# A matrix-memory cell kernel: the transposes of x move from TensorE to VectorE and DMA

### What does this kernel compute?

```python
x = x + 0.5 * ffn(layernorm(x))
x = x + cell(layernorm(x))        # changed stage: 8 sequences of 1024 rows, 8 heads
x = x + 0.5 * ffn(layernorm(x))

def cell(x):
    q, k, v, o = x @ Wq.T, x @ Wk.T, x @ Wv.T, x @ Wog.T
    i, f = 15 * tanh((x @ Wi.T + bi) / 15), 15 * tanh((x @ Wf.T + bf) / 15)
    for t in range(S):                       # per head
        m_new = max(f[t] + m, i[t])
        C = exp(f[t] + m - m_new) * C + exp(i[t] - m_new) * outer(k[t], v[t])
        n = exp(f[t] + m - m_new) * n + exp(i[t] - m_new) * k[t]
        h[t] = (q[t] @ C) / (max(abs(q[t] @ n), exp(-m_new)) + 1e-6)
        m = m_new
    return (sigmoid(o) * (layernorm(h) * ln_w + ln_b)) @ Wout.T
```

### What was edited?

From the step for rows 3 on, x is no longer turned by TensorE. SP moves the normalised rows in 32x32 squares with 16 DMA transfers per step into half of the output buffer, and two VectorE transposes turn the squares in place and write them back over `x_ln`; ScalarE and VectorE then read `xt_hi` and `xt_lo`'s source from there instead of PSUM. For this, statistics and normalisation of x run one step further ahead (n+3), in the second half of the step. The residual is loaded into the other half of the output buffer, added in place, and its load waits for the store. GpSimd adds the mask for the second head group (VectorE did), and ScalarE copies `cols` out of PSUM (VectorE did).

```diff
# SP
+            def move_squares(n):
+                sp.wait_ge(S["xn_done"], n.count(2, 2))
+                for a in range(P // SQ):
+                    for b in range(P // SQ):
+                        sp.dma_start(squares[b * SQ:(b + 1) * SQ, :, a], squares_of[n.parity][a * SQ:(a + 1) * SQ, :, b])\
+                            .then_inc(S["squares_moved"], 16)
...
                 sp.dma_start(part(n, dst), y_out[:, :, :]).then_inc(stored, 16)
+                if third:
+                    move_squares(n + 3)
                 if res:
+                    sp.wait_ge(stored, n.count(16, 16))
                     load_res(n + 1)
# GpSimd
+            def second_exponents(n, first=False):
+                pool.wait_ge(S["d_wide_loaded"], n.count(16, 16))
+                if not first:
+                    pool.wait_ge(S["a_done"], n.count(4))
+                nc.gpsimd.tensor_tensor(wt[:, 1]..., d_wide[:, HG:2 * HG]..., mask..., ALU.add).then_inc(S["e_second_done"], 1)
...
                     spread(n, 1)
+                    second_exponents(n + 1)
                     for c in range(2):
                         out_gate(n + 1, c, last=not ln_ahead)
# ScalarE
+            def turn_from_squares(n):
+                act.wait_ge(S["og_mm"], n.count(2))
+                for b in range(2):
+                    act.wait_ge(S["turned"], n.count(2, b + 1))
+                    nc.scalar.activation(xt_hi[:, 2 * b:2 * b + 2], xf[n.parity][:, 2 * b:2 * b + 2], ACT.Copy)\
+                        .then_inc(S["xt_hi_done"], 1)
...
             def e_cols(n):
+                act.wait_ge(S["rows_turned"], n.count(1, 1))
+                nc.scalar.activation(cols[:, n.parity], gb[:, 256:256 + 2 * ROWS]..., ACT.Copy).then_inc(S["cols_done"], 1)
# VectorE
+            def turn_squares(n):
+                dve.wait_ge(S["squares_moved"], (n + -3).count(MOVES, MOVES))
+                for b in range(2):
+                    ks = slice(2 * b, 2 * b + 2)
+                    nc.vector.transpose(xf[n.parity][:, ks].rearrange("p k (j t) -> p k j t", j=2), by_k[:, ks]).then_inc(S["turned"], 1)
...
-                exponents(n, 1)
                 attend(n, 0, 0)
-                if ln_ahead:
+                if first:
                     x_stats(n + 2)
...
                 attend(n, 1, 0)
-                if ln_ahead:
+                if first:
                     x_norm(n + 2)
+                elif ln_ahead:
+                    turn_squares(n + 2)
                 normalise(n, 0)
-                cols_evac(n + 1)
...
+                if third:
+                    x_stats(n + 3)
                 normalise(n, 1)
+                if third:
+                    x_moments(n + 3)
                 h_statistics(n, 1)
                 hot_evac(n, 0)
...
+                if third:
+                    x_norm(n + 3)
                 residual(n, 1)
# TensorE
                 scores(n, 1, 1)
-                if ln_ahead:
+                if first:
                     turn(n + 2)
                 if ahead:
                     pe.wait_ge(S["og_tanh_done"], f.count(2, 1))
                     v_proj(f, 1)
```

More of the change, by code:

```diff
@@ L622, in mlstm_phase @@
         x_ln = this.x[:, :, :].rearrange("p (u c) d -> p u c d", u=2)
-        x_res, y_out = weights["out_buffer"][:, 0:2], weights["out_buffer"][:, 2:4]
+        y_out, moved = weights["out_buffer"][:, 0:2], weights["out_buffer"][:, 2:4]
+        SQ = 32
+        squares = moved.rearrange("p j (k a i) -> p (j k) a i", a=P // SQ, i=SQ)
+        by_k = moved.rearrange("p j (k t) -> p k j t", k=KD)
+        squares_of = [x_ln[:, u].rearrange("p j (k a i) -> p (j k) a i", a=P // SQ, i=SQ) for u in range(2)]
+        xf = [x_ln[:, u].rearrange("p j d -> p (j d)").rearrange("p (k t) -> p k t", k=KD) for u in range(2)]
+        MOVES = 16 * (P // SQ) ** 2
         xt_hi, xt_lo = sb("xt_hi", [P, KD, TOK], F32R), sb("xt_lo", [P, KD, TOK], F32R)
@@ L666, in mlstm_phase @@
             hot_mm hot_hi_done hot_lo_done y_mm y_done res_loaded
-            q_written k_written q_stacked k_stacked"""
+            q_written k_written q_stacked k_stacked squares_moved e_second_done"""
         S = {k: sem(k) for k in names.split()}
@@ L684, in steps @@
             front(At(0, 0))
-            step(At(0, 0), True, True)
+            step(At(0, 0), True, True, True, True)
             with eng.Fori(0, NS // 2 - 2) as pair:
                 for u in (1, 2):
[L688 to L691, removed]
+                    step(At(pair, u), True, True, True, False)
+            step(At(0, NS - 3), True, True, False, False)
+            step(At(0, NS - 2), True, False, False, False)
+            step(At(0, NS - 1), False, False, False, False)
         @block.sync
@@ L701, in load_res @@
             def load_res(n):
-                sp.dma_start(x_res[:, :, :], part(n, src)).then_inc(S["res_loaded"], 16)
+                sp.dma_start(y_out[:, :, :], part(n, src)).then_inc(S["res_loaded"], 16)
             def write_parts(n, split, parts, scratch, written):
@@ L723, in read_both, with spread_d @@
                 read_stack(n, (0, 0, 1), q_stack, q_scratch, "q_written", "q_stacked")
-            def spread_d(n):
+            def spread_d(n, front=False):
                 sp.wait_ge(S["chain"], n.count(CHAIN, D_SUMMED))
@@ L731, in spread_d, with step @@
                                  d_scratch.rearrange("(g j) t -> j g t", j=HG)[j].partition_broadcast(DK)).then_inc(S["e_d_loaded"], 16)
+                if not front:
+                    sp.wait_ge(S["e_second_done"], n.count(1))
                 sp.dma_start(d_wide[:, :, :].rearrange("p h t -> p (h t)"), d_scratch.rearrange("h t -> (h t)").partition_broadcast(P))\
                     .then_inc(S["d_wide_loaded"], 16)
-            def step(n, res, ln):
+            def move_squares(n):
[4 more added lines that the diff above has]
+                            .then_inc(S["squares_moved"], 16)
+            def step(n, res, ln, third):
                 if res:
@@ L741, in step @@
                 if ln:
-                    sp.wait_ge(S["turned"], (n + 1).count(2, 2))
-                    load_ln(n + 3)
+                    sp.wait_ge(S["xt_lo_done"], (n + 2).count(2, 2))
+                    load_ln(n + 4)
                 sp.wait_ge(S["y_done"], n.count(2, 2))
                 sp.dma_start(part(n, dst), y_out[:, :, :]).then_inc(stored, 16)
+                if third:
+                    move_squares(n + 3)
                 if res:
+                    sp.wait_ge(stored, n.count(16, 16))
                     load_res(n + 1)
@@ L753, in _ @@
             write_both(At(0, 0))
-            spread_d(At(0, 0))
+            spread_d(At(0, 0), front=True)
             read_both(At(0, 0))
+            sp.wait_ge(S["turned"], 4)
+            load_ln(At(0, 3))
             with sp.Fori(0, NS // 2 - 2) as pair:
                 for u in range(2):
-                    step(At(pair, u), True, True)
+                    step(At(pair, u), True, True, True)
             for n in range(NS - 4, NS):
                 if n == NS - 2:
-                    sp.wait_ge(S["turned"], 2 * NS)
+                    sp.wait_ge(S["xt_lo_done"], 2 * NS)
                     sp.wait_ge(stored, 16 * (NS - 2))
                     following.load(sp, next_view)
-                step(At(0, n), n + 1 < NS, n + 3 < NS)
+                step(At(0, n), n + 1 < NS, n + 4 < NS, n + 3 < NS)
         @block.gpsimd
@@ L785, in out_gate @@
                 if last and c == 0:
-                    pool.wait_ge(S["e_done"], n.count(2, 2))
+                    pool.wait_ge(S["e_done"], n.count(1, 1))
                 pool.wait_ge(S["og_done"], n.count(2, c + 1))
@@ L810, in h_rstd_of, with step @@
                 nc.gpsimd.tensor_tensor(h_rstd[:, :], h_veps[:, :], minus_half[:, 0:1], ALU.pow).then_inc(S["h_rstd_done"], 1)
+            def second_exponents(n, first=False):
+                pool.wait_ge(S["d_wide_loaded"], n.count(16, 16))
+                if not first:
+                    pool.wait_ge(S["a_done"], n.count(4))
+                nc.gpsimd.tensor_tensor(wt[:, 1].rearrange("p j c t -> p (j c) t"),
+                                        d_wide[:, HG:2 * HG].rearrange("p j (c t) -> p (j c) t", c=2),
+                                        mask[:, :].unsqueeze(1).broadcast_to([P, 2 * HG, C]), ALU.add).then_inc(S["e_second_done"], 1)
             def front(n):
+                second_exponents(n, first=True)
                 out_gate(n, 0, first=True)
                 out_gate(n, 1, first=True)
-            def step(n, ahead, ln_ahead):
-                if ln_ahead:
+            def step(n, ahead, ln_ahead, third, first):
+                if first:
                     x_rstd(n + 2)
@@ L820, in step @@
                 h_rstd_of(n, 0)
+                if third:
+                    x_rstd(n + 3)
                 if not ahead:
@@ L883, in e_cols @@
             def e_cols(n):
+                act.wait_ge(S["rows_turned"], n.count(1, 1))
```

(42 more changed lines are left out.)

### What does the profiler show before the change?

How to read it: one execution, slowest core, us unless ns; L and a number is a source line. 1 busy time by engine, 2 the same in 40 slices (tenths; PEclk the granted TensorE clock), 3 DMA queues, 4 the chain that set the end, 5 groups by cost and what they waited for, 6 DMA issues and landing times. The chain is left out here.

```text
span 2035.0 us, 36748 instructions
## 1 busy us (share of the span) xinstructions
PE 1980.6 (97%) x11520; PEld 1681.7 (83%) x11520; DVE 1678.0 (82%) x3301; ACT 1229.3 (60%) x2444; POOL 585.2 (29%) x655
## 2 busy tenths in 40 slices
PE   6999999997999999999999999999997999999998
PEld 4788888886988888888988888888885777777777
DVE  7888888875888888888888888888887888888875
ACT  5878888784544444453544444444543877778776
POOL 3212222201242424242433434242423221222210
PEclk9999999999999999999999999999997999999999
DMA  4544444444555565656464655656563244444431
GB/s 165 119 104 122 115 115 122 103 112 142 160 168 179 151 186 155 183 159 178 151 176 153 172 169 156 185 153 184 157 188 112 83 104 104 116 113 121 103 83 63
DMA packets 339136, 284.00 MB, mean 140 GB/s; under 512 B 246960, under 2 KB 255680, under 8 KB 327184
## 3 DMA queue, kind: packets, MB, share of 16 engines
q1 hardware_dynamic: 333584, 273.55, 47.7%
q10 hardware_dynamic: 5328, 9.52, 1.5%
q0 software_dynamic: 176, 0.34, 0.0%
HBM read 169.83 MB, written 84.15 MB: 125 GB/s over the span
## 5 line engine op out<-in xcount | busy, mean ns | idle before, releaser
L455 DVE TENSOR_TENSOR ffn_h_lo<-ffn_hb,ffn_h_hi 128x512 fp32r<-128x512 f32 x512 | 351.1, 686 | 87.8 <-ACT ffn_h_hi L360 76.1
L356 ACT ACTIVATE ffn_hb<-ffn_hb,w_b 128x512 f32<-128x512 f32 x512 | 336.7, 658 | 70.1 <-PE ffn_hb L496 60.5
L360 ACT ACTIVATE ffn_h_hi<-ffn_hb 128x512 fp32r<-128x512 f32 x512 | 307.0, 600 | 16.2
L897 ACT ACTIVATE cell_wt<-cell_wt,cell_cols 128x128 f32<-128x128 f32 x512 | 159.5, 392 | 27.3 <-DVE cell_wt L1070 27.3
L301 POOL TENSOR_TENSOR ffn_veps<-ffn_mv,ln_eps 128x4 f32<-128x4 f32 x30 | 6.1, 204 | 581.7 <-DVE ffn_mv L385 581.7
L802 POOL TENSOR_TENSOR cell_state_bd<-cell_state,w_head_mask 128x260 f32<-128x260 f32 x126 | 76.8, 631 | 294.3 <-DVE cell_state L1109 261.8
L1264 PE MATMUL cell_wb<-vo_hi,cell_xt_hi 128*128 128x512 f32 x384 | 158.0, 412 | 0.8 <-ACT cell_og L877 0.7
L1266 PE MATMUL cell_wb<-vo_lo,cell_xt_hi 128*128 128x512 f32 x384 | 150.9, 393 | 0.0
L1265 PE MATMUL cell_wb<-vo_hi,cell_xt_lo 128*128 128x512 f32 x384 | 150.0, 391 | 0.0
L1264 PE MATMUL cell_wb<-cell_xt_hi,qk_hi 128*128 128x256 f32 x512 | 143.0, 279 | 0.0
L1266 PE MATMUL cell_wb<-cell_xt_lo,qk_hi 128*128 128x256 f32 x512 | 142.7, 279 | 0.0
(11 more groups left out here) (198 smaller groups left out, 5860.9 us busy)
## 6 DMA issues: line engine op xcount, KB each, us to landing
cell_d_wide<-cell_d_scratch SPq DMA_DIRECT2D x32, 1024.0 KB, 5.3
ffn_moved<-ffn_xn SPq DMA_DIRECT2D x448, 64.0 KB, 2.3
cell_k_stack<-cell_k_scratch SPq DMA_DIRECT2D x96, 256.0 KB, 6.0
cell_q_stack<-cell_q_scratch SPq DMA_DIRECT2D x96, 256.0 KB, 8.2
x_after_ffn<-out_buffer SPq DMA_DIRECT2D x16, 1024.0 KB, 3.8
x_first<-x_after_ffn SPq DMA_DIRECT2D x32, 512.0 KB, 9.2
out_buffer<-x_after_ffn SPq DMA_DIRECT2D x32, 512.0 KB, 4.1
cell_q_scratch<-cell_q_parts SPq DMA_DIRECT2D x32, 512.0 KB, 2.8
```

Of the source, the lines that this page charges most:

```text
L356: nc.scalar.activation(bank[:, :], bank[:, :], ACT.Gelu_apprx_tanh, bias=b1[:, j:j + 1]).then_inc(gelu_done, 1)
L360: nc.scalar.activation(h_hi[:, j % RING], bank[:, :], ACT.Copy).then_inc(h_hi_done, 1)
L455: nc.vector.tensor_tensor(h_lo[:, j % RING], h_bank[j % RING][:, :], as_f32(h_hi[:, j % RING]), ALU.subtract)\
L897: last = nc.scalar.activation(wt[:, g, j, c], wt[:, g, j, c], ACT.Exp, bias=cols[:, n.parity, c, r:r + 1])
```

### How fast was the old version?

| what | before |
|---|---|
| median of 3 runs | 2035.34 us (2033.99 to 2035.82) |
| profiled execution: own time, span | 2036.78 us, 2035.0 us |
| granted TensorE clock over the span | 0.99 |
| PE busy, share of the span | 1980.6 us, 97% |
| DVE busy | 1678.0 us, 82% |
| ACT busy | 1229.3 us, 60% |
| POOL busy | 585.2 us, 29% |
| from 600 to 1500 us (inside the cell): PE, DVE, ACT, POOL busy | 900.0, 775.5, 415.4, 326.2 us |
| same stretch: mean busy share of the DMA engines | 0.57 |

### Faster or slower?

The kernel now needs 9.9% more time.

| what | before | after |
|---|---|---|
| median | 2035.58 us (2033.99 to 2035.89) | 2235.07 us (2233.27 to 2239.48) |
| ratio, 95% interval | | 1.0985 (1.0966 to 1.1004) |
| span of the profiled execution | 2035.0 us | 2233.4 us |
| PE busy, share of the span | 97% | 92% |
| granted TensorE clock over the span | 0.99 | 0.964 |

The kernel is 199 us slower. That is 6.9 us for each of the 29 changed steps.

What follows compares the result with a forecast made beforehand. TensorE was taken to bound the cell, with VectorE close behind. New waits of 0.7 us a step against 0.4 us gained gave 29 x 0.3 = 9 us slower: 2044 us, range 2016 to 2060 us.

Steps and rivals of the forecast that it cites:

- The step that failed: SP's sixteen moves per step: said to issue where SP waits anyway and land in time, so given no cost.
- the statistics that moved: VectorE's 1.27 us statistics of x, moved from the step's start to just ahead of the second normalisation, delaying hot_lo.
- The gain: Eight transposes (0.81 us) leave TensorE in 29 steps; the output gate's tanh limits the gain to about 0.4 us each.
- The new waits: TensorE's waits on VectorE's delayed chain, hot_lo and xt_lo, put at 0.7 us a step.
- hot_lo's part: The subtraction behind the second normalisation: about 1.2 us later in one step, 0.5 us in the other; 0.76 us slack used up.
- xt_lo's part: VectorE's xt_lo before the next gates: same delay as hot_lo, now also reading SBUF while GpSimd adds masks.

### Why was the prediction wrong?

The direction was right and the size was not: 2044 us with a range up to 2060 us was forecast, 2235.07 us was measured. The direction says little for the working, as most of the loss came from two things that it gave no price.

**The step that failed** is the sentence that the sixteen moves per step "are issued by SP in a stretch where it waits anyway, and should land in time"; it put their cost at nothing. This is the main cause of the outcome. Each move holds SP for 0.61 us, 10.5 us for the sixteen with the gaps between them, and they stand between the store of one step and the writes of q and k of the next. SP's long wait, up to 16.4 us a step before the change, lies ahead of that store, where the moves cannot use it; after the store no wait of SP was longer than 3.4 us. The q stack therefore comes late, the first scores wait for it by 2.4 us a step (the mean from 600 to 1500 us), and in the step shown the clock falls behind the wait. Put on the kernel before, with nothing beside them but the residual added in place and its load moved behind the store, the moves cost 225 us. Left out of the changed kernel, or issued behind the reads of the stacks, or packed into four transfers with the same bytes, they cost nothing that can be seen beside the rest: 2161.33, 2160.65 and 2156.87 us. So the traffic was not the trouble. The landing was late as well, as VectorE waited for it by 1.2 us a step, but it did not make the loss: on the kernel before, no engine but SP waited for the moves to land.

The price stood in the trace of the kernel before. Its feed-forward stages issue the same kind of move, 64 KB in 128-byte runs, and each held SP for 0.63 us (minimum, median and maximum in ns in this row):

```profile
L263 SPq DMA_DIRECT2D ffn_moved<-ffn_xn x448: 585/629/1185, 52.5 to 1980.3; - x150
```

Sixteen times that is 10 us, in a step of 33 us.

The Trainium skill, "DMA: Bandwidth & Descriptors", section "Issuing engines are not separate DMA queues", says that the time an engine's sequencer spends on starting a transfer is usually small relative to the transfer. The trace differs here: 0.61 us held against 2.0 us to landing, and the sixteen holds add up while the landings overlap.

**A second step was left out altogether**: the normalisation of x for step n+3 had moved ahead of the last residual of step n, for which TensorE waits before it projects k. The prediction priced the statistics that moved and not this. With the moves issued last the kernel still took 2160.65 us, 126 us over before, and TensorE waited for that residual 2.0 us in every step. With the normalisation also put behind the residual it took 2062.25 us, 98 us less. With half of the masks back on VectorE instead, and the order left as changed, it took 2092.72 us, 68 us less. Both runs shorten the same wait, so the two figures overlap and do not add. The wait was that long because the normalisation takes 2.9 us beside GpSimd and not 1.0 us, and q_d ahead of it 2.3 us and not 1.2 us. TensorE's clock also halves behind this wait in some steps: over the span it was 0.97 with the wait and 0.99 in both runs that shortened it.

The Trainium skill, "SBUF — State Buffer", section "Who interferes with whom", says that a VectorE instruction with both inputs in SBUF contends with GpSimd's reads, and that `tensor_scalar` can contend in its two-port modes, while one with at most one SBUF input outside those modes doesn't. The trace agrees: q_d has two SBUF inputs and went from 1.17 to 2.26 us when GpSimd's instruction beside it grew from 1.29 to 2.39 us, the normalisation, a `tensor_scalar`, went from 1.00 to 2.92 us, and the residual, one of whose inputs is in PSUM, took 0.68 us beside the same work of GpSimd. No run shows the normalisation without GpSimd's output gates in its new place, so that part of the cause is read from the rows and not tested by itself.

**The two costs do not add.** The moves cost 225 us on the kernel before, the rest of the change costs 126 us without them, and together they cost 199 us. In the changed kernel TensorE waits for the residual only 2.1 us in all from 600 to 1500 us, and with the moves left out 47.6 us: while the q stack comes last, the residual is there in time. This is why leaving out the main cause gave back only 74 us. Why the moves cost 25 us more on the kernel before than the whole change does is not settled.

**The steps behind the small forecast** held in kind, and one of them in size. With the moves issued last and the normalisation behind the residual the kernel is 27 us slower than before, or 0.9 us a step; the forecast for these terms was 9 us, or 0.3 us. The gain was sized well: the transposes' removal was said to be worth about 0.4 us a step, because the gate's tanh comes next, and TensorE's way from the last scores to the second half of v fell by 0.45 us, with 0.2 us of wait on the tanh in it. The new waits, put at 0.7 us a step, are the term that was mis-sized: the way to the product that needs hot_lo grew by 0.15 us in one step and 0.88 us in the next, and the way from there to the gates that need xt_lo by 0.69 us in every step. That is about 1.2 us a step in the steps from 900 to 1150 us. Less the gain it makes 0.75 of the 0.9 us; the rest lies elsewhere in the step. hot_lo's part fits the prediction, which had hot_lo late by 1.2 us in one step and 0.5 us in the other, with 0.36 us of slack left (0.76 less 0.4): 0.84 and 0.14 us remain. So it is xt_lo's part that was put too low. The idle time that the profile records before these two products, 0.7 us in every second step and 0.3 us in each, is only a part of it. xt_lo itself grew from 1.28 to 1.72 us in a step of the changed kernel; GpSimd was then working on the state, and not adding masks as the prediction had it.

### What carries over to other kernels?

An engine that issues transfers is an engine with a program order and a price for each instruction: before adding transfers, read how long one of that kind holds the issuing engine, multiply, and look at what is queued behind them and who waits for it. Its idle time counts only on the side of the waits where the new work can start. When an instruction is moved, price every place it moved ahead of, not only the one under discussion, and price it beside what the other engines do there.

### What did the runs show of the hardware?

- The hold per transfer is nearly independent of its size. SP was held 0.61 us by 32 KB in 256 runs of 128 bytes, 0.63 us by 64 KB in 512 runs, 0.75 us by 128 KB in 1024 runs, and 0.36 to 0.47 us by 512 KB loads and stores of whole rows. It can be longer right behind other issues: 1.04 us for the 8 KB write of d behind the writes of q and k, 0.30 us when it left by itself.
- A small write takes long when it leaves together with large ones: the 8 KB write of d needed 4.3 us from issue until the read that waits for it started, against 1.3 us when it left 3.8 us behind the k write.
- A wait of 2 to 2.6 us on TensorE was followed by a granted clock of 0.50 to 0.67 for about 4 us, both behind the late stacks and behind the late residual. In one such step a wait of 2.57 us so cost about 1.7 us more, an estimate from the two rows at 0.51 and 0.64. It did not follow every wait: of two steps of the kernel without moves, one kept 1.00 after 1.90 us and one fell after 2.00 us.
- VectorE and GpSimd lengthen each other. VectorE's q_d ended 0.55 us behind the GpSimd instruction beside it, whether that took 1.29 or 2.39 us. GpSimd's product with `ln_b` took 1.28 us in one place and 2.28 us beside VectorE's mask addition and normalisation.
